# The store of the k0 difference block moved from GpSimd's to SyncE's DMA queue

### Which function is being tuned?

```python
def _conn_dense(kernel_bool, x):
    w = jnp.where(kernel_bool, jnp.float32(1.0), jnp.float32(-1.0))
    return x @ w
h = jnp.concatenate([x, -x], axis=-1)
h = s0 * _conn_dense(k0, h)          # k0: 2048 x 4096
h = jax.nn.relu(h) * 2
h = s1 * _conn_dense(k1, h)          # k1: 4096 x 4096
h = jax.nn.relu(h) * 2
h = s2 * _conn_dense(k2, h)          # k2: 4096 x 1024
...
x = x + 0.5 * ffn(layernorm(x))
x = x + attention(layernorm(x), Wq, Wk, Wv, Wo, bo)
x = x + 0.5 * ffn(layernorm(x))
```

### Which lines change?

The store of the k0 difference block to `d0_scr` (8 stores of 1 MB, in the first half alone) is issued by SyncE's queue instead of GpSimd's. What it reads, what it waits for, and who waits for it are the same; the places in the two streams, and the counts by which each queue waits for its eighth DMA back, are not.

```diff
@@ -424,7 +424,7 @@
                     tslot = b.op("vector", lambda E, ds=dsl: E.tensor_scalar(
                         out=ds, in0=ds, scalar1=deriv[:, 0:1], scalar2=None,
                         op0=ALU.mult), (), "dv")
-                    st_["t_w_stash"] = b.dma("gpsimd", d0blk, dsl,
+                    st_["t_w_stash"] = b.dma("sync", d0blk, dsl,
                                              reads=(tslot,))
                     st_["slot_stash"][sl] = st_["t_w_stash"]
                     tslot = (tslot,)
```

### What did one profiled run look like?

The page is one execution under the profiler, slowest core; times in us unless marked ns, Lnnn a source line. Parts: engine busy times, 40 slices in busy tenths (PEclk is TensorE's granted clock), DMA queues, the critical chain, the costliest instruction groups (busy, mean ns, idle before and its releaser), DMA issues.

```text
span 3539.1 us, 35805 instructions; the slowest of 8 cores (3519.9 to 3539.1 us)
## 1 busy us (share of the span) xinstructions
PE 3056.7 (86%) x14600; PEld 1400.6 (40%) x14600; DVE 532.4 (15%) x593; ACT 444.6 (13%) x745; POOL 176.2 (5%) x216
## 2 busy tenths in 40 slices
PE   3651999997899999986787577999999999999998
PEld 1220444443344444433334423444444444444443
DVE  4120111101100000023665822000000100000000
ACT  1110010100030100000121402210100022011000
POOL 0000000000000000000000000000000000000000
PEclk9885999999999999998898588999999999999999
DMA  3239464645522213254211062232323222222322
GB/s 97 76 84 166 130 179 125 181 117 146 155 80 84 85 58 95 72 165 149 50 24 30 1 218 70 96 104 69 96 78 116 84 84 87 80 84 60 95 95 95
DMA packets 217265, 350.48 MB, mean 99 GB/s; under 512 B 40720, under 2 KB 163600, under 8 KB 216848
## 3 DMA queue, kind: packets, MB, share of 16 engines
q0 software_dynamic: 81248, 200.30, 20.8%
q1 hardware_dynamic: 122784, 126.40, 11.7%
q10 hardware_dynamic: 13072, 21.50, 1.9%
HBM read 251.70 MB, written 83.89 MB: 95 GB/s over the span
## 4 chain that ended last, share of the span: by engine, by line
PE 80%; DVE 7%; DMA 6%; another core or an unknown queue 2%; ACT 2%; issue 2%; DVEq 0%; ACTq 0%; SPq 0%; POOL 0%; POOLq 0%
PE ps_b L512 28%; PE ps_a L512 21%; PE ps_b L446 7%; PE ps_b L572 6%; PE ps_a L446 6%; PE ps_a L572 4%; DMA sb<-k 2%; DMA sb<-k2pm_scr 2%; PE ps_b L700 2%; PE ps_b L968 1%; PE ps_t L310 1%; DMA xst<-x_scr 1%; DVE sb L418 1%; ACT sb L812 1%
## 5 line engine op out<-in xcount | busy, mean ns | idle before, releaser
L512 PE MATMUL ps_b<-sb 128*128 128x512 bf16 x4672 | 1301.8, 380 | 85.7 <-DVE sb L344 82.3
L512 PE MATMUL ps_a<-sb 128*128 128x512 bf16 x3520 | 1051.5, 379 | 10.6 <-DVE sb L344 4.9
L512 PEld LDWEIGHTS ps_b<-sb 128*128 128x128 bf16 x4672 | 457.5, 98 | 637.7 <-issue 95.1
L512 PEld LDWEIGHTS ps_a<-sb 128*128 128x128 bf16 x3520 | 344.4, 98 | 426.9 <-issue 17.7
L572 PE MATMUL ps_b<-sb 128*128 128x512 bf16 x1216 | 279.4, 392 | 47.5 <-DVE sb L344 21.9
L446 PE MATMUL ps_b<-sb 128*128 128x512 bf16 x1168 | 268.5, 389 | 53.1 <-DVE sb L424 53.1
L446 PE MATMUL ps_a<-sb 128*128 128x512 bf16 x880 | 206.2, 392 | 52.0 <-DVE sb L424 35.0
L523 ACT ACTIVATE sb<-ps_b,deriv 128x512 bf16<-128x512 f32 x146 | 100.3, 687 | 915.4 <-PE ps_b L512 905.2
L572 PEld LDWEIGHTS ps_b<-sb 128*128 128x128 bf16 x1216 | 120.7, 100 | 204.2 <-issue 71.7
L572 PE MATMUL ps_a<-sb 128*128 128x512 bf16 x832 | 187.3, 386 | 14.4 <-DMA sb<-k2pm_scr 9.8
L446 PEld LDWEIGHTS ps_b<-sb 128*128 128x128 bf16 x1168 | 116.4, 100 | 198.8 <-issue 68.0
(11 more groups left out here) (94 smaller groups left out, 1019.2 us busy)
## 6 DMA issues: line engine op xcount, KB each, us to landing
sb<-k1pm_scr POOLq DMA_DIRECT2D x96, 1024.0 KB, 7.1
sb<-k POOLq DMA_DIRECT2D x40, 1024.0 KB, 5.9
k1pm_scr<-sb SPq DMA_DIRECT2D x32, 1024.0 KB, 10.7
sb<-d_scr SPq DMA_DIRECT2D x24, 1024.0 KB, 5.3
sb<-k2pm_scr POOLq DMA_DIRECT2D x24, 1024.0 KB, 7.9
x_scr<-sb SPq DMA_DIRECT2D x21, 512.0 KB, 3.0
sb<-x_in SPq DMA_DIRECT2D x19, 512.0 KB, 12.5
sb<-x_scr SPq DMA_DIRECT2D x19, 512.0 KB, 11.6
```

The source lines that it names most:

```text
L512: E.matmul(tile7[r], wst[:, qq, c3 % 8, nn * 128:(nn + 1) * 128], a1[:, c3, t2 * 512:(t2 + 1) * 512], start=(c3 == 0), stop=(c3 == 31)),
```

### How long did it take before?

| what | value |
|---|---|
| median of 3 runs | 3538.19 us (3536.1 to 3538.67) |
| profiled execution | 3540.68 us, span of its slowest core (core 3) 3539.1 us |
| spans of the 8 cores | 3519.9 to 3539.1 us, granted clock 0.933 to 0.936 |
| TensorE busy | 3056.7 us (86%) |
| VectorE, ScalarE, GpSimd busy | 532.4, 444.6, 176.2 us |
| the chain that ended last | PE 80%, DVE 7%, DMA 6%, another core or an unknown queue 2%, ACT 2%, issue 2% |

### What happened to the run time?

New time over old: 0.9944, so faster.

The changed kernel took 0.9944 of the time before (95% interval 0.9934 to 0.9954), some 20 us less: faster, by less than half of the 42 us forecast, and near the upper end of the stated range. Its median is 3519.2 us (before, in the same sessions: 3538.27 us). The profiled execution took 3516.28 us.

A forecast was written before the change was run, and what follows sets the result against it. The prediction took layer 0 as a loop never saturating TensorE, with casts and k1 loads held behind the eighth stash in GpSimd's in-order queue. Sum: 3538.2 - 72 + 30 = 3496 us, range 3466 to 3524.

The forecast's parts named there:

- What the change unblocks: GpSimd's in-order queue: casts no longer stand behind the eighth stash, first k1 block ready when layer 0 ends; 72 us back.
- What the casts cost in their new place: Start of layer 0: 10 to 15 us more for each of the first two k0 blocks, 5 us for normalisation start; 30 us lost.
- The adverse way: Layer 0: casts' large packets starve small-row k0 loads, four or more periods grow 20 us each, 3546 us; slower: 0.04.
- Everything after the first k1 block is unchanged: Rest of the kernel after layer 1's first k1 block: no change in time claimed.

### Why was the prediction right in direction and wrong in size?

The forecast was 3496 us, 42 us less; the kernel became 20 us faster (3519.2 us; ratio 0.9944, 0.9934 to 0.9954). That lies inside the stated range of 3466 to 3524, close to its upper end. The main cause of what was measured: with the stash out of GpSimd's in-order stream, the four DRAM-to-DRAM casts of Wq to Wo go out at 4 us instead of 250; that frees 71.2 us before layer 1 and costs 47.3 us before layer 0. Issuing the casts early with the stash (the store of the k0 difference block) left on GpSimd's queue gave the same two stage times within 0.5 us and, within the interval, the same time (3516.1 us, ratio 0.9928, 0.9904 to 0.9951).

**What the change unblocks: right.** The prediction said that the casts waited only for the eighth stash to be issued, and that the first k1 blocks behind them would be ready when layer 0 ends, worth 72 us. From the first matmul of layer 0 to that of layer 1 the mean over the cores fell from 280.0 to 208.8 us, 71.2 less; TensorE's wait fell from 74.73 to 0.89 us, and two waits of 4.7 us together were left where the next k1 blocks are still late.

**What the casts cost in their new place: the step that failed.** The prediction put 10 to 15 us on each of the first two k0 blocks and 5 us on the start of normalisation, 30 us. Measured: 47.3 us on the first block, nothing on the second (its ScalarE load took 4.1 us again) and nothing on normalisation (its first statistics began at 12.20 us, before at 12.86). The mis-sized term is thus the wait for the first k0 block. The estimate took its slowdown from a 1 MB store that took 10.7 us beside other transfers, against 5.4: a factor of two, as if the queues shared the bytes. The packets show turns instead. From 55 to 90 us the casts' queue and the two k0 loads' queues moved 155 packets each, of 26 KB for the casts and of 512 bytes for the loads; ScalarE's k0 load took 52.3 us instead of 4.1 and landed 3 us behind the last cast. With the casts cut to packets of 1 KB the same load took 26.7 us and landed with casts still running. With only two casts early the loss was 9.6 us (mean start of layer 0 at 66.5 us instead of 56.9), with none early nothing. The loss is thus 4 to 5 us more than "end of the casts less the 52 us at which the block is wanted" (casts ending at 95 and at 56 us), about what a k0 load takes by itself, and that is readable from the trace before: the last cast, issued at 5 us and landing after 80.6 us as before, ends at 86 us, 34 us too late; beside the x loads they ended at 95.

The Trainium skill, "DMA: Bandwidth & Descriptors", section on queues, rings and completion order, says that each DMA engine goes round the queues that have work and switches only at packet boundaries. The changed kernel's trace agrees: 155, 155 and 155 packets. With the casts cut small the counts were 1843 and 1024, so there the turns were not one for one.

**The adverse way was the right mechanism with the wrong course.** The prediction named casts whose large packets starve the k0 loads, and gave it four or more periods of 20 us each, 80 us. It struck one block only. The loads of the second block are issued only once the first block has been subtracted (SyncE's at 104.88 us, ScalarE's at 121.94), and by then the casts, which ended at 95.1 us, were over.

**"Everything after the first k1 block is unchanged": not quite.** The stash's queue has a small price of its own at the start of attention. With the stash on SyncE's queue, the stretch from layer 2's last matmul to the first projection takes 64.0 us in the changed kernel against 61.4 before, 66.1 against 62.0 with the casts held back, and 67.9 against 61.3 with two casts early. There the x loads land later: ScalarE's eight in 20.3 us against 17.4, 22.4 against 18.2, and 23.5 against 16.5 (medians, mean of the cores). In the changed kernel this costs little, since layer 2 to the attention projections takes 892.9 us instead of 890.3. With the casts out of the way it costs more: 3475.3 us with the stash on SyncE's queue and 3465.0 with it on GpSimd's; with two casts early, 3484.0 and 3474.6. So, with the casts held back or partly held back, the moved store alone costs 9 to 10 us, of which this stretch shows 4.1 and 6.6. Why is open. The two streams hold the same attention loads in the same order. One thing differs in every core: SyncE's first transposing load of Wq is issued 0.23 to 0.44 us behind ScalarE's first x load in the four kernels with the stash on SyncE's queue, and 0.01 to 0.08 us behind it in the four others. No run took that apart.

The whole is +47.3 - 71.2 + 2.6 - 1.3 = -22.5 us (rounded terms) for the mean core. The slowest core alone, which sets the time, gained 20 by the ratio.

### What carries over to other kernels?

A DMA without dependencies runs where the in-order stream in front of it lets it run: moving one waiting store can release other transfers hundreds of microseconds earlier, so follow what stood behind it, and ask what it now collides with. When a large contiguous transfer meets short-row loads, compare the sizes of their packets, as a bytes-for-bytes share can be far off. With packets as far apart as here (26 KB to 512 bytes), take the load as landed only when the large transfer ends, and compare that end with the moment the load is wanted. Here holding the four casts back to a stretch with DMA room was worth 76 us against the kernel before (ratio 0.9785), nearly four times the moved store.

### What did the hardware show unexpectedly?

- A load issued 0.3 us ahead of the first cast on another queue (SyncE's first k0 load, at 3.52 us) landed together with one issued in the midst of them: it took 94.6 us, behind x loads in its own queue, where it took 17.6 in the kernel before.
- Issued together, the last of the four casts landed after 80.6 us between layers 0 and 1, and after 89.8 us at the start of the kernel, beside 4 MB of x loads; issued one at a time late in the kernel, each took 21 to 29 us.
- The queue that issued eight stores in the first 300 us changed the landing of loads over a millisecond later: in three pairs of kernels the stage up to attention was longer by 8.9 us (no cast early), 7.0 (two) and 1.6 (all four) with the stores on SyncE's queue.
- The profile names one releaser for a wait, and the name can mislead: the first wait of attention, 9.9 to 12.2 us in every core of every kernel, is put down to an x load in most cores with the stores on SyncE's queue and to VectorE in all others. VectorE was itself waiting for an x load (6.28 us of the 10.19 in the kernel before, core 0).
